# The output add moved ahead of the first maxima, and the first attention begun on half of x

### Which function is being tuned?

```python
x = x + tanh(g_xattn[0]) * L0_xattn(layernorm(x), ctx)
x = x + tanh(g_ffn[0])   * L0_ffn(layernorm(x))          # spiking units
x = x + tanh(g_xattn[1]) * L1_xattn(layernorm(x), ctx)   # 16 heads
x = x + tanh(g_ffn[1])   * L1_ffn(layernorm(x))          # 8 experts, top 2
x = x + tanh(g_xattn[2]) * L2_xattn(layernorm(x), ctx)   # 4 heads, rotary, mask
x = x + tanh(g_ffn[2])   * L2_ffn(layernorm(x))          # 8 experts, top 2
x = x + tanh(g_xattn[3]) * L3_xattn(layernorm(x), ctx)   # 16 heads, rotary
x = x + tanh(g_ffn[3])   * L3_ffn(layernorm(x))          # experts choose tokens
```

### Which lines change?

In `many_heads` the add of the projected output moves ahead of the first maxima, and the expert merge (`takes`) behind them. The first attention starts when tiles 0 to 15 have scale and shift; statistics, scale and shift of tiles 16 to 31 are made inside it, the square root by GpSimd's power. The block `rstd_block "r0"`, with its eight warming products and its square root on ScalarE, goes. The weights of layer 0 are loaded between the two halves of x. The attentions get fillers in the steps before their first scores, and `few_heads` runs three fillers per tile in place of two.

```diff
 load_inputs:
+            pool.tensor_tensor(g.rstd[:, 0:NT // 2], g.half_a[:, :], g.power[:, :], ALU.pow).then_inc(g.rooted, 1)
...
+            dve.wait_ge(g.x_in[0], 16)
+            for n in range(NT // 2):
+                dve.bn_stats(g.bn6[:, n, :], g.x[:, n, :]).then_inc(g.stats_done, 1)
...
+            half_variance(dve, g, Chain(dve, halves), 0)
+            dve.wait_ge(g.rooted, 2)
+            half_shift(dve, g, 0)
 l0_attention, VectorE:
+                at = NT // 2 + (t - STATS) * 2
+                if NT // 2 <= at < NT:
+                    if t == STATS:
+                        dve.wait_ge(g.x_in[1], 16)
+                    for i in range(2):
+                        dve.bn_stats(g.bn6[:, at + i, :], g.x[:, at + i, :]).then_inc(g.stats_done, 1)
+                if t == STATS + NT // 4 + 1:
+                    dve.wait_ge(g.stats_done, NT)
+                    half_variance(dve, g, Chain(dve, halves), 1)
+                if t == STATS + NT // 4 + 3:
+                    dve.wait_ge(g.rooted, 3)
+                    half_shift(dve, g, 1).then_inc(shifted, 1)
 many_heads, TensorE:
+                if k and not d:
+                    keep_busy(pe, g, pST[:, G - 1, :], 5)
 many_heads, VectorE:
-                if n:
-                    dve.wait_ge(y_in[n.v], n.round * (16 * CHOICES) + 16 * CHOICES)
-                    takes(n, 0)
+                if o:
+                    dve.wait_ge(projected, o.n + 1)
+                    dve.wait_ge(biased, o.n + 1)
+                    if c:
+                        dve.wait_ge(scored, c.n * G + HALF)
+                    dve.scalar_tensor_tensor(tile_of(g.x, o.n), pS[:, 0, OUT], gate, tile_of(g.x, o.n), ALU.mult,
+                                             ALU.add).then_inc(added, 1)
                 if f:
                     dve.wait_ge(divided, f.n * 2 + 1)
                     dve.tensor_tensor(oT[:, f.two, :], pO[:, O], over[:, :], ALU.mult).then_inc(divided, 1)
                 if c:
                     dve.wait_ge(scored, c.n * G + HALF)
-                    if o:
-                        dve.wait_ge(projected, o.n + 1)
                     dve.wait_ge(max_turned, cnt(c.n - 1))
                     largest(c, 0)
                 if n:
-                    dve.wait_ge(merged, n.n * MERGES + 1)
-                    takes(n, 1)
+                    dve.wait_ge(y_in[n.v], n.round * (16 * CHOICES) + 16 * CHOICES)
+                    takes(n, 0)
...
-                if o:
-                    dve.wait_ge(projected, o.n + 1)
-                    dve.wait_ge(biased, o.n + 1)
-                    dve.scalar_tensor_tensor(tile_of(g.x, o.n), pS[:, 0, OUT], gate, tile_of(g.x, o.n), ALU.mult,
-                                             ALU.add).then_inc(added, 1)
...
                 if c:
                     dve.wait_ge(scored, c.n * G + G)
                     largest(c, 1)
-                elif o:
+                elif o or n:
                     carry()
+                if n:
+                    dve.bn_aggr(mv[:, n.v, :], bn6[:, n.v, :]).then_inc(merged, 1)
                 if o:
                     dve.bn_stats(tile_of(g.bn6, o.n), tile_of(g.x, o.n))
 few_heads, TensorE:
-                for h in range(2):
+                for h in range(3):
                     keep_busy(pe, g, pS[:, h, :], 1, 384)
...
+                if k and not c:
+                    keep_busy(pe, g, pS[:, 3, :], 5)
 build:
-            lambda: (rstd_block(nc, g, "r0"), l0_attention(nc, g, io)),
+            lambda: (l0_attention(nc, g, io),),
```

More of the change, by code:

```diff
@@ L125, with half_variance, half_shift @@
 HALF_PI = 1.5707963267948966
+HALF_STEPS = 8
+def half_variance(dve, g, ch, half):
+    tiles = slice(half * NT // 2, (half + 1) * NT // 2)
+    a, b = g.half_a[:, :], g.half_b[:, :]
+    even, odd, even2, odd2 = (g.bn6[:, tiles, i] for i in (1, 4, 2, 5))
+    mean, var = g.mv[:, tiles, 0], g.mv[:, tiles, 1]
+    ch.link(dve.tensor_tensor(a, even, odd, ALU.subtract))
+    ch.link(dve.tensor_tensor(a, a, a, ALU.mult))
+    ch.link(dve.tensor_tensor(b, even2, odd2, ALU.add))
+    ch.link(dve.tensor_scalar(b, b, 1.0 / D, None, ALU.mult))
+    ch.link(dve.scalar_tensor_tensor(var, a, 0.25, b, ALU.mult, ALU.add))
+    ch.link(dve.tensor_tensor(b, even, odd, ALU.add))
+    ch.link(dve.tensor_scalar(mean, b, 0.5, None, ALU.mult))
+    ch.mark(dve.tensor_scalar(a, var, LN_EPS, None, ALU.add))
+def half_shift(dve, g, half):
+    tiles = slice(half * NT // 2, (half + 1) * NT // 2)
+    return dve.scalar_tensor_tensor(g.shift[:, tiles], g.mv[:, tiles, 0], -1.0, g.rstd[:, tiles], ALU.mult, ALU.mult)
 def load_inputs(nc, g, io):
@@ L135, in load_inputs @@
         ang, turns, low = m.sb("ang", [P, NT, F]), m.sb("turns", [P, NT, F]), m.sb("low", [P, NT, F])
-        pos_in, steps, waved = m.sem("pos_in"), m.sem("steps"), m.sem("waved")
+        pos_in, steps, waved, halves = m.sem("pos_in"), m.sem("steps"), m.sem("waved"), m.sem("halves")
         READY = 11
@@ L148, in _ @@
                 sp.dma_start(g.x[:, tiles, :], io["x"][:, tiles, :]).then_inc(g.x_in[half], 16)
+                if half == 0:
+                    for dst, src in g.loads["L0a"]:
+                        sp.dma_start(dst, src).then_inc(g.weights_in["L0a"], 16)
             for i in range(NT // 8):
@@ L151, in _ @@
                              ).then_inc(g.ctx_rows_in[i], 16)
-            for name in ("L0a", "L0f"):
-                for dst, src in g.loads[name]:
-                    sp.dma_start(dst, src).then_inc(g.weights_in[name], 16)
+            for dst, src in g.loads["L0f"]:
+                sp.dma_start(dst, src).then_inc(g.weights_in["L0f"], 16)
+        @block.gpsimd
+        def _(pool):
+            pool.memset(g.power[:, :], -0.5).then_inc(g.rooted, 1)
+            pool.wait_ge(g.rooted, 1)
+            pool.wait_ge(halves, HALF_STEPS)
+            pool.tensor_tensor(g.rstd[:, 0:NT // 2], g.half_a[:, :], g.power[:, :], ALU.pow).then_inc(g.rooted, 1)
         @block.scalar
@@ L187, in _ @@
             assert ch.n == READY + 2
[L189 to L198, removed]
+            dve.wait_ge(g.x_in[0], 16)
+            for n in range(NT // 2):
+                dve.bn_stats(g.bn6[:, n, :], g.x[:, n, :]).then_inc(g.stats_done, 1)
+            dve.wait_ge(waved, 2)
+            ch.mark(dve.tensor_scalar(sin_q[:, :, 0:F], sin_q[:, :, F:2 * F], -1.0, None, ALU.mult))
+            ch.mark(dve.tensor_scalar(cos_q[:, :, F:2 * F], cos_q[:, :, 0:F], 1.0, None, ALU.mult))
+            dve.wait_ge(g.stats_done, NT // 2)
+            half_variance(dve, g, Chain(dve, halves), 0)
+            dve.wait_ge(g.rooted, 2)
+            half_shift(dve, g, 0)
 def load_later(nc, g):
@@ L309, in l0_attention @@
     N2, EPS, SMOOTH = 2 * D, 1e-8, 9.0
+    STATS = 2
     ROOT, XS, AS, DEN = 4, 10, 6, slice(T, T + 1)
@@ L321, in l0_attention @@
         half_gate = m.sb("half_gate", [P, 1])
+        halves, shifted = m.sem("halves"), m.sem("shifted")
         consts, ones = m.sb("consts", [S, 4]), m.sb("ones", [S, 1])
@@ L347, in _ @@
             for t in range(SCORE, NT + MIX):
+                if t == STATS + NT // 4 + 2:
+                    pool.wait_ge(halves, HALF_STEPS)
+                    pool.tensor_tensor(g.rstd[:, NT // 2:], g.half_a[:, :], g.power[:, :], ALU.pow).then_inc(g.rooted, 1)
                 k = t - MIX
@@ L418, in _ @@
                         act.wait_ge(united, n - XS + 1)
+                    if n == NT // 2:
+                        act.wait_ge(shifted, 1)
                     act.activation(xn[:, n % XS, :], g.x[:, n, :], ACT.Identity, scale=g.rstd[:, n:n + 1],
@@ L1046, in step @@
                                           [P, 2, H, W]), ALU.mult).then_inc(turns, 1)
+                if n:
+                    dve.wait_ge(merged, n.n * MERGES + 1)
+                    takes(n, 1)
+                    dve.wait_ge(merged, n.n * MERGES + 2)
+                if p:
+                    dve.wait_ge(merged, cnt(p.n - 3) * MERGES)
+                    dve.tensor_scalar(where[:, p.v, :], tile_of(g.slots2, p.n), 1.0, None, ALU.mult
+                                      ).then_inc(placed, 1)
                 elif n:
@@ L1051, in step @@
                     dve.wait_ge(merged, n.n * MERGES + 3)
-                if n and not o:
-                    carry()
-                if o:
-                    dve.wait_ge(projected, o.n + 1)
-                    dve.wait_ge(biased, o.n + 1)
-                    dve.scalar_tensor_tensor(tile_of(g.x, o.n), pS[:, 0, OUT], gate, tile_of(g.x, o.n), ALU.mult,
-                                             ALU.add).then_inc(added, 1)
[L1059 to L1064, removed]
                 if o:
@@ L1069, in step @@
                     largest(c, 1)
-                elif o:
+                elif o or n:
                     carry()
+                if n:
+                    dve.bn_aggr(mv[:, n.v, :], bn6[:, n.v, :]).then_inc(merged, 1)
                 if o:
```

(7 more changed lines are left out.)

### What does the profiler show before the change?

One profiled execution on the slowest core, in us unless ns is written; L12 is line 12 of the kernel. 1 busy time (PEld: TensorE's weight loads), 2 busy tenths in 40 slices (PEclk: granted clock), 3 DMA queues, 4 the chain that ended last, 5 costly groups with the idle time before them and its releaser, 6 DMA issues. The chain is left out here.

```text
span 1529.2 us, 39416 instructions
## 1 busy us (share of the span) xinstructions
PE 1174.6 (77%) x13146; PEld 952.1 (62%) x13146; DVE 913.0 (60%) x2773; ACT 676.9 (44%) x1868; POOL 672.8 (44%) x1010
## 2 busy tenths in 40 slices
PE   3777969999845994999982899938998889653664
PEld 2556937777534994788861799935666666442332
DVE  4664646666674444676748799946555565477221
ACT  4764525554346441443525677723333333144221
POOL 1774432232126662755303644258655543000686
PEclk8997969999976997887975899967878899765898
DMA  4004000000013983211110666511000000230232
GB/s 125 16 10 151 1 9 9 7 7 5 2 56 121 279 269 88 52 42 38 29 56 0 191 192 187 160 38 32 20 20 22 18 12 4 105 90 5 39 45 32
DMA packets 105987, 98.75 MB, mean 65 GB/s; under 512 B 35404, under 2 KB 81292, under 8 KB 105068
## 3 DMA queue, kind: packets, MB, share of 16 engines
q1 hardware_dynamic: 91564, 74.78, 16.7%
q0 software_dynamic: 14272, 22.04, 6.9%
HBM read 75.58 MB, written 19.92 MB: 62 GB/s over the span
## 5 line engine op out<-in xcount | busy, mean ns | idle before, releaser
L833 PE MATMUL a_pS<-a_kS,a_qT 32*128 32x308 f32 x512 | 107.7, 496 | 46.0 <-DVE g_x L1057 42.3
L989 DVE TENSOR_REDUCE a_nmax<-a_pS 128x8 f32<-128x616 f32 x128 | 102.0, 797 | 67.1 <-PE a_pS L833 67.1
L954 ACT ACTIVATE a_exT<-a_pST 77x2048 f32<-77x2048 f32 x64 | 119.9, 1874 | 31.3 <-PE a_pST L859 31.3
L932 ACT ACTIVATE a_kT<-a_pF,g_b_l 128x77 f32<-128x77 f32 x64 | 20.9, 326 | 250.3 <-PE a_pF L850 236.4
L814 POOL TENSOR_TENSOR a_kS<-a_kT,a_quad 128x308 f32<-128x308 f32 x64 | 44.8, 700 | 133.1 <-ACT a_xT L940 125.9
L2115 POOL DMA_INDIRECT m2e_xg<-rows,m_index x71 | 67.6, 952 | 71.6 <-PE m2e_pX L2156 64.9
L833 PEld LDWEIGHTS a_pS<-a_kS,a_qT 32*128 32x128 f32 x512 | 42.7, 197 | 70.2 <-issue 36.9
L859 PE MATMUL a_pST<-a_qM,a_kS 32*77 32x128 f32 x2048 | 85.5, 283 | 1.1 <-DVE a_qM L1009 1.1
L2115 POOL DMA_INDIRECT m1e_xg<-rows,m_index x71 | 67.3, 947 | 33.2 <-PE m1e_pX L2156 24.6
L2164 PE MATMUL m1e_pU<-m1e_xT,m1e_w_up 128*128 128x128 f32 x568 | 78.4, 283 | 1.9 <-DVE m1e_hT L2238 1.9
L2164 PE MATMUL m2e_pU<-m2e_xT,m2e_w_up 128*128 128x128 f32 x568 | 76.6, 279 | 0.7 <-issue 0.7
(11 more groups left out here) (518 smaller groups left out, 3542.0 us busy)
## 6 DMA issues: line engine op xcount, KB each, us to landing
m2e_w_up<-in_up SPq DMA_DIRECT2D x71, 258.0 KB
m1e_w_up<-in_up SPq DMA_DIRECT2D x71, 256.0 KB
results<-m1e_y SPq DMA_DIRECT2D x71, 64.0 KB
results<-m2e_y SPq DMA_DIRECT2D x71, 64.0 KB
a_ctxT<-in_ctxT SPq DMA_DIRECT2D x96, 38.5 KB, 1.7
g_x<-in_x SPq DMA_DIRECT2D x2, 1024.0 KB, 6.7
g_down_swiglu<-in_down SPq DMA_DIRECT2D x2, 1024.0 KB, 7.8
g_down<-in_down SPq DMA_DIRECT2D x1, 2048.0 KB, 10.5
```

The source lines that it names most:

```text
L833: pe.matmul(pS[:, i, 0:J * S], group(qT, r)[:, c.v, :], group(kS, r)[:, c.v, :, :].rearrange("p j s -> p (j s)"), start=True, stop=True).t ...
L954: act.activation(exT[:, d.two, :].rearrange("s (q x) -> s q x", q=G), pST[0:S, :, :], ACT.Exp, scale=float(W) ** -0.5).then_inc(exped, 1)
L989: return dve.tensor_reduce(to, pS[:, :, 0:J * S].rearrange("p q (i j s) -> p q i j s", s=S, j=SIDE), AX.X, ALU.max, negate=True).then_inc( ...
```

### How fast was the old version?

| what | value |
|---|---|
| median of 3 runs | 1530.68 us (1524.78 to 1541.61) |
| profiled execution, time / span | 1531.03 us / 1529.2 us |
| busy: PE, DVE, ACT, POOL | 1174.6, 913.0, 676.9, 672.8 us |
| mean granted TensorE clock | 0.851 |
| score products L833, whole span | 107.7 us busy; 46.0 us idle ahead of them, 42.3 of it until the output add L1057 |
| of that idle time until L1057, layer 1 (230 to 380 us) | 10.7 us in 24 waits |
| fillers of `few_heads` (L216, to a_pS) | 64, 17.4 us, mean 356 ns |
| window 1100 to 1300 us (inside layer 3's attention) | PE busy 175.53, DVE 114.86 of 200 us, clock 0.88 |

### Faster or slower?

New time over old: 0.9648, so faster.

The kernel went from a median of 1529.38 us to 1481.32 us (4 runs of each); the ratio is 0.9648 with a 95% interval of 0.9556 to 0.9741. The ratio leaves out one run after, of 1493.18 us, that fell in a slower state than the others, so it is not the ratio of the two medians. The kernel is faster by 3.5%, and by more than the prediction's range allowed.

A forecast was written before the change was run, and what follows sets the result against it. TensorE was taken as layer 3's busy engine (175.53 of 200 us), its largest wait being for the output add. The terms 25 + 2 + 4 - 3 gave 28 us gained, so 1502 us, range 1484 to 1522 us.

The forecast's parts named there:

- Layer 3, forecast as 25 us gained: Layer 3's attention: with the add ahead of the maxima, nearly all of TensorE's 29.2 us output-add wait goes; 25 us counted.
- a part that returns: Layer 3's attention: some of the removed add wait may come back as a wait for the second maxima or the queries.
- Layer 1, forecast as 2 us gained: Layer 1's attention: exchanging add and maxima leaves VectorE's work ahead of the second scores; 2 of 10.7 us counted.
- The start, forecast as 4 us gained: First attention: normalising begins near 17 us instead of 22.06, context loads still queue; 4 of 5 us gained.
- Layer 2, forecast as 3 us lost: Layer 2's attention: third filler adds 11.4 us to TensorE, mostly absorbed by waits or repaid by the clock; 3 us lost.
- The strongest way to the other side: The delayed add holds up layer 3's chain, its wait only changing name, and fillers cost 11.4 us: about 1540 us.

### Why was the prediction too small?

The main cause of the faster time is the new VectorE order in layer 3's attention. With that order alone the kernel took 1482.0 us against 1533.6 us, and with the whole change 1481.3 us against 1529.4. The attention of layer 3 fell from 313.7 us to 257.0 with it. The output add no longer stands between TensorE and the second half of the scores: one add per tile had kept it idle for up to 1.6 us, behind the expert merge, the rotation and a statistic.

**Layer 3, forecast as 25 us gained: 56.7 us gained, the wait rightly forecast and the clock left out.** The prediction took the whole gain to be the wait, 29.2 us in the trace, less a part that returns. That part of it was right: with the order alone TensorE's idle time in the stage fell from 58.8 to 31.5 us, by 27.3. The step that failed is a silent one: the sum put at nothing what the products themselves would gain, as if they kept their length. The same 3778 products took 225.56 us in place of 254.95, another 29.4 us. The reason is TensorE's granted clock. With the gaps it went between full and half (four neighbouring stretches of the trace before read 0.94, 0.60, 0.94, 0.65), and 108.9 us of the stage were at half; with the order alone 48.6 us were, nearly all of it ahead of the steady tiles and behind them (in the steady tiles 58.4 us before, from 1052 to 1290 us, and 1.2 us with the order alone, from 1052 to 1250). That the gaps did this was shown by filling them: four idle products per tile in the old order's gap put the steady tiles at 0.99, and the products took about 226.7 us, as quick as with the new order.

The Trainium skill says in "TensorE: Matmul & The Clock Gate", Part 1, that the throttled state is the default and that activity releases it. The traces agree: 0.83 over this stage with the gaps, 0.91 with the gaps filled or gone. The section on the second failure mode of that page says that TensorE idling briefly between groups of products can make the clock swing between its two states; this kernel's gaps, 1.1 us in the mean (29.2 us in 26 waits) and 1.6 at most, are such a case, with 29.4 us of product time at stake.

The two halves are not independent. With the clock restored by idle products and the wait kept the stage gained 19.2 us, and taking the wait away then gave 37.5 more: a fast TensorE ahead of the old order only waits longer.

**Layer 1, forecast as 2 us gained: 4.5 us lost.** The prediction saw rightly that VectorE's sum of work ahead of the second scores stays the same. It named the add's new wait for the first scores, but only as a danger to layer 3, and charged nothing for it here. This wait leaves VectorE idle for 0.34 us in a typical tile, and in this layer the second scores wait for the end of VectorE's work (0.62 us in that tile). With the new order alone the stage took 221.47 us, against 216.94 before (216.9 to 218.9 in five traces with the old order). The second scores had waited 10.7 us in 24 waits for the add; they now waited 14.8 us in 24 for the maxima. The Trainium skill's "PSUM — Partial Sum Buffer", section on bank collisions, says that two engines must not access one bank at the same time; the add reads the bank that the first scores are written to. No run here shows what happens without that wait.

**The start, forecast as 4 us gained: 1.5 to 4.5 us lost.** An earlier beginning is not an earlier end. The first scores waited for the context, which was issued behind x and the context rows on the same DMA queue, and began at 24.17 us against 23.92 before; the prediction had named this queue but charged 1 us for it. It had normalising begin near 17 us, where 18.38 was measured. The square root of 16 columns by GpSimd's power took 2.94 us the first time and 2.93 the second, and the second time, at 51.66 us inside the attention, the pipeline stood behind it: VectorE waited 1.69 us for GpSimd's next result and 1.61 us for a later one. With the changed start, the old VectorE order and the change's fillers in layer 2 the first attention ended at 127.76 us, against 125.5 to 126.3 with the old start. One rival was not run: the eight warming products went with the old block, and a score product of the first attention took 421 ns until 36.4 us in place of 33.0, against 270 later.

**Layer 2, forecast as 3 us lost: 5 to 13 us gained.** The prediction counted 11.4 us of added products (32 of 356 ns) and let waits and the clock pay back most of it. The 11.4 us is too much, as these products overlap: the 64 of before were busy 17.4 us in all, so half as many again come to 8.7. With a third filler per tile and five ahead of the first scores, and nothing else changed, the kernel took 1523.5 us against 1533.6 us, so more than their cost came back. That the clock paid it is likely but not shown. Over seven traces the stage is longer with more half-clock time, nearly in step: with three fillers 175.35, 181.06 and 192.63 us at 38.8, 51.1 and 76.6 us of half clock, with two 185.22, 190.46, 192.11 and 195.23 us at 67.1, 77.6, 82.2 and 91.9. But the two groups overlap, and the 192.63 us, which ran on another chip, is longer than the kernel before, so the third filler does not by itself set the clock. The share of the five and of the third was not taken apart.

**The strongest way to the other side** was that the wait only changes its name. It did not in layer 3, where the listed wait of the second scores for the maxima is 2.4 us after; in layer 1 it did, from the add to the maxima.

In the profiled pair 58.6 us of layer 3 and 9.9 of layer 2, less 5.3 of layer 1 and 4.5 of the start, make 58.7 of its 61.3 us. The medians differ by 48 us, and by 51.6 for the new order alone, so the medians do not show what the other parts add; runs of one kernel lie up to 24 us apart (1469.68 to 1493.18 after). What stays open is how the gain divides between moving the add and moving the expert merge: only the order as a whole was run.

### What carries over to other kernels?

A wait of TensorE that returns in every tile can cost more than its length if the granted clock swings in that stage (here 27.3 us of idle time and 29.4 us of product time): read the granted clock over neighbouring stretches of the stage, and count what the products lose besides the wait. To tell the two apart, fill the gap with idle products; if the other products get shorter, the clock was the price, and if the stage still gains when the gap itself goes, that was the wait's. When an operation moves ahead in an engine's order, look at which new wait it brings to the place where it now stands. And one trace of a stage whose clock swings proves little: the same layer 2 code took from 175 to 193 us.

### What did the runs show of the hardware?

In layer 3's attention before, TensorE's clock was at half for 108.9 of 313.7 us, though no output-add wait was longer than 1.6 us; with the order alone it was for 48.6 of 257.0 us. Idle products between the others made the stage shorter, by 19.2 us for 28.0 us of added work. A clock raised ahead of the steady tiles did not last: with fillers ahead of the first scores alone it was at full from 1034.1 to 1044.3 us and then at half until 1058.0, 115.9 us at half in all. GpSimd's power of two tensors took 2.94 us for 16 columns on 128 partitions and 0.57 us for one column, so its price grows with the columns; the prediction gave it no price of its own.
